# A Toeplitz stage with 8 channels and 16 positions on the partitions, in a gated convolution and attention kernel

## The edit

The partitions of the Toeplitz stage now hold 8 channels x 16 positions, so that one 128 x 128 block-Toeplitz table per 8 channels takes the place of all shifts along an axis. v is projected with tokens on the partitions (`value`, 192 columns; for the other axis from a re-ordered copy `xTr`), and transposes bring it to (position, channel) x tokens (`turn`). A product of a 0/1 selection matrix in bf16 with three bf16 pieces of the coefficients spreads them over the partitions (`table`), and VectorE masks the result to the own channel (`masked`). 48 products of 128 columns do both axes (`product`), their results are transposed back (`back`), summed on VectorE (`added`), multiplied by u on VectorE and GpSimd (`gate`), and `mix` delivers tokens directly, without the 16 transposes at the end. The output bias of the coefficient network is read broadcast to all partitions by one more DMA, and TensorE's first coefficient layer waits for that DMA with the two of its weights. The host lays out Wo and the biases to match. The diff, cut to its core (the removed `uv`, `conv` and `mix` stand above):

```diff
@@ -34,12 +34,11 @@
-CG = 32
-NG = D1 // CG
-HB = P // CG
-HR = H // HB
-TAPS = SHIFTS // 2 + HR
-LAG = HR - 1
+CB = 8
+BLOCKS = D1 // CB
+BB = 4
+CG = BB * CB
+PIECES = 3
 HEADS, HD, KS = 12, 8, 7
 HG = 4
...
-        uh = sb("uh", [P, NG, TOK // HB], where=early)
-        diag = [sb("diag0", [P, NG, HR, TAPS // HR, CG], where=early), sb("diag1", [P, NG, TAPS, CG], where=early)]
-        taps = sb("taps", [P, 2, NG, TAPS], where=early)
-        yT = vw[0:C, 0:HB, :].rearrange("c j n -> c (j n)")
+        vtok = [sb(f"vtok{a}", [P, BLOCKS, H, CB], where=early) for a in range(2)]
+        vT = [sb(f"vT{a}", [P, BLOCKS, P], where=early) for a in range(2)]
+        toep = [sb(f"toep{a}", [P, H, D1], where=early) for a in range(2)]
+        u_sb = sb("u_sb", [P, BLOCKS * P], where=early)
+        conv = [vtok[a][:, :, :, :].rearrange("p g n c -> p (g n c)") for a in range(2)]
+        xTr = u_sb[0:C + 1, 0:TOK]
+        wsum = vT[1][:, :, :].rearrange("p g n -> p (g n)")
+        gated = vT[0][:, :, :].rearrange("p g n -> p (g n)")
+        piece = sb("piece", [P, 2 * D1], BF16, where=early)
+        second = sb("second", [P, 2 * D1], BF16, where=early)
+        sel = sb("sel", [P, SHIFTS, CB], BF16, where=early)
+        whole = xn[0:PIECES * SHIFTS, 0:4, :].rearrange("p t c -> p (t c)")
+        rest = xn[0:PIECES * SHIFTS, 4:8, :].rearrange("p t c -> p (t c)")
...
+            nc.gpsimd.memset(xT[C:C + 1, :], 1.0).then_inc(s_row1, 1)
+            nc.gpsimd.memset(xTr[C:C + 1, :], 1.0).then_inc(s_row1, 1)
-            nc.gpsimd.memset(xT[C:C + 1, :], 1.0).then_inc(s_init, 1)
-            for g in range(NG):
-                build_diag(nc.gpsimd, 1, g).then_inc(s_diag[1], 1)
+            pool.wait_ge(s_ve, 22)
+            pool.wait_ge(s_added, 6)
+            for c in range(CHUNKS):
+                gate(nc.gpsimd, 1, c).then_inc(s_gate[1], 1)
...
+            act.dma_start(ob_sb[:, :, :].rearrange("p a c -> p (a c)"),
+                          obs.unsqueeze(0).to_broadcast([P, 2 * D1])).then_inc(s_rpew, 16)
...
-            for f, (kind, g) in enumerate(UV):
-                act.wait_ge(s_uv, f + 1)
-                base = V_BU if kind == 2 else V_BV
-                act.activation((vh, vw, uh)[kind][:, g, :], bank[f % 6][:, :], ACT.Silu,
-                               bias=vec[:, base + g:base + g + 1]).then_inc(s_uve, 1)
-
-            act.wait_ge(s_mix, 1)
-            for j in range(0, HB, 2):
-                act.activation(natural(j), mixed(j), ACT.Copy).then_inc(s_mixe, 1)
+            def value(n):
+
+                act.wait_ge(s_v, n + 1)
+                a, n0 = (1, 2 * n) if n < 8 else (0, 2 * n - 16)
+                act.activation(vtok[a][:, :, H - 2 - n0:H - n0, :].rearrange("p g n c -> p n g c"),
+                               v_bank[n % 4][:, 0:2 * D1].rearrange("p (n g c) -> p n g c", n=2, g=BLOCKS),
+                               ACT.Silu).then_inc(s_ve, 1)
+
+            def gates(k):
+
+                act.wait_ge(s_v, 17 + k)
+                col = V_BU + (k > 3)
+                act.activation(u_sb[:, k * 512:(k + 1) * 512], v_bank[(16 + k) % 4][:, :], ACT.Silu,
+                               bias=vec[:, col:col + 1]).then_inc(s_ve, 1)
+
+            def turned_out(j):
+
+                act.wait_ge(s_turn, j + 1)
+                act.activation(vT[VT_ORDER[j // 6]][:, BB * (j % 6):BB * (j % 6) + BB, :].rearrange("p g n -> p (g n)"),
+                               turn_bank[j % 2][:, :], ACT.Copy).then_inc(s_turned[j % 2], 1)
+
+            def conv_out(m):
+
+                act.wait_ge(s_toep, m + 1)
+                k = m % 6
+                a = VT_ORDER[m // 6]
+                act.activation(conv_view(a, k), conv_psum(a, k, v_bank[(22 + m) % 4][:, :]), ACT.Copy).then_inc(s_conv[m % 2], 1)
+
+            for n in range(8):
+                value(n)
+            for k in range(8):
+                value(8 + k)
+                if k < 6 and k % 2:
+                    turned_out(k)
+            for k in range(6):
+                gates(k)
+                if k % 2:
+                    turned_out(6 + k)
+            act.activation(preload[:, :], cst[:, K_EPS:K_EPS + 1], ACT.Sqrt)
+            for m in (0, 2, 4):
+                conv_out(m)
+            for k in range(6):
+                if k % 2 == 0:
+                    conv_out(6 + k)
+                act.wait_ge(s_back, BACK_ORDER.index(k) + 1)
+                act.activation(wsum[:, k * 512:(k + 1) * 512], back_bank[k % 4][:, :], ACT.Copy).then_inc(s_wsum, 1)
 
...
                 pe.matmul(rpe_mean[:, 0:2 * SHIFTS], mean_w[:, :], rsq[:, :, :], start=True, stop=True).then_inc(s_rpe_mean, 1)
                 pe.wait_ge(s_rpe_x, 2 * i + 2)
                 if i == 0:
-                    pe.wait_ge(s_rpew, 32)
+                    pe.wait_ge(s_rpew, 48)
                 if i < LAYERS:
                     for a in range(2):
                         mm = pe.matmul(rpe_lin[:, a * SHIFTS:(a + 1) * SHIFTS], lw_sb[:, a, i, :], ry[:, a, :],
-                    for g in range(NG):
-                        for j in range(HB):
-                            s0 = H - 1 - LAG - HR * j
-                            n0 = (a * NG + g) * TAPS
-                            mm = pe.matmul(rpe_lin[CG * j:CG * j + CG, n0:n0 + TAPS], ow_sb[:, a, CG * g:CG * g + CG],
-                                           ry[:, a, s0:s0 + TAPS], start=True, stop=True)
+                    for k in range(PIECES):
+                        mm = pe.matmul(rpe_lin[k * SHIFTS:(k + 1) * SHIFTS, a * D1:(a + 1) * D1], ry[:, a, :], ow_sb[:, a, :],
+                                       start=True, stop=True)
                 mm.then_inc(s_taps_mm, 1)
 
...
+            def value(n):
+
+                if n == 0:
+                    pe.wait_ge(s_uvw, 32)
+                    pe.wait_ge(s_row1, 1)
+                if n < 8:
+                    pe.wait_ge(s_tpe, n // 2 + 1)
+                if n >= 4:
+                    pe.wait_ge(s_ve, n - 3)
+                if n == 8:
+                    pe.wait_ge(s_row1, 2)
+                    pe.wait_ge(s_xTr, CHUNKS)
+                for i in range(2):
+                    k = 2 * (n % 8) + 1 - i
+                    cols = (xT[:, :] if n < 8 else xTr)[:, k * P:(k + 1) * P]
+                    mm = pe.matmul(v_bank[n % 4][:, i * D1:(i + 1) * D1], cols, wv_sb[:, :], start=True, stop=True)
+                mm.then_inc(s_v, 1)
+
+            def gates(k):
+
+                pe.wait_ge(s_ve, 13 + k)
+                to = v_bank[(16 + k) % 4]
+                if k < 4:
+                    mm = pe.matmul(to[:, :], wu_sb[:, 0:P], xT[0:C, k * 512:(k + 1) * 512], start=True, stop=True)
+                else:
+                    for half in range(2):
+                        mm = pe.matmul(to[64 * half:64 * half + 64, :], wu_sb[:, P:D1], half_rows(xT, 8 * (k - 4), half),
+                                       start=True, stop=True)
+                mm.then_inc(s_v, 1)
+
+            def turn(j):
+
+                a = VT_ORDER[j // 6]
+                if j % 6 == 0:
+                    pe.wait_ge(s_ve, 8 + 8 * (j // 6))
+                if j >= 2:
+                    pe.wait_ge(s_turned[j % 2], j // 2)
+                for q in range(BB):
+                    g = BB * (j % 6) + q
+                    mm = pe.transpose(turn_bank[j % 2][:, q * P:(q + 1) * P],
+                                      vtok[a][:, g, :, :].rearrange("p n c -> p (n c)"), ident)
+                mm.then_inc(s_turn, 1)
+
+            def table(k):
+
+                if k == 0:
+                    pe.wait_ge(s_taps, 1)
+                if k >= 2:
+                    pe.wait_ge(s_masked, k - 1)
+                a = VT_ORDER[k // 8]
+                for i in range(2):
+                    n = 2 * (k % 8) + i
+                    mm = pe.matmul(table_bank[k % 2][:, i * D1:(i + 1) * D1],
+                                   sel[0:PIECES * SHIFTS, n:n + H, :].rearrange("s n c -> s (n c)"),
+                                   piece[0:PIECES * SHIFTS, a * D1:(a + 1) * D1], start=True, stop=True)
+                mm.then_inc(s_table, 1)
+
+            def product(m):
+
+                a, k = VT_ORDER[m // 6], m % 6
+                j = 6 * (m // 6) + k
+                if m % 6 == 0:
+                    pe.wait_ge(s_masked, 8 + 8 * (m // 6))
+                pe.wait_ge(s_turned[j % 2], j // 2 + 1)
+                if m < 4:
+                    pe.wait_ge(s_ve, 19 + m)
+                else:
+                    pe.wait_ge(s_conv[m % 2], (m - 4) // 2 + 1)
+                to = v_bank[(22 + m) % 4][:, :].rearrange("p (n q c) -> p n q c", n=H, q=BB)
+                for q in range(BB):
+                    g = BB * k + q
+                    mm = pe.matmul(to[:, :, q, :], vT[a][:, g, :], toep[a][:, :, CB * g:CB * g + CB], start=True, stop=True,
+                                   skip_group_check=True)
+                mm.then_inc(s_toep, 1)
+
+            def back(r):
+
```

(233 more changed lines are left out.)

103 lines of the change are left out of this document (38 added, 65 removed).

## What the kernel has to compute

```python
def rpe_forward(pos, pw, pb, lw, lb, ow, ob):
    x = relu(pos @ pw + pb)
    for i in range(3):
        x = relu(srms(x)) @ lw[i] + lb[i]
    return relu(srms(x)) @ ow + ob

def tno_apply(v, a, axis):               # a Toeplitz product of length 16 along one axis, for each channel
    n = v.shape[axis]
    y = rfft(v, 2 * n, axis=axis); af = rfft(a, 2 * n, axis=axis)
    return irfft(af * y, 2 * n, axis=axis)[:n]

xn = srms(x)
u = silu(xn @ Wu + bu)                   # 96 -> 192
v = silu(xn @ Wv + bv)
a_h, a_w = tno_coeffs(16, r2...), tno_coeffs(16, r1...)   # 32 shifts x 192 channels each, from rpe_forward
out = u * (tno_apply(v, a_h, rows) + tno_apply(v, a_w, columns))
x1 = out @ Wo + bo + x
```

## Where the time went without the edit

| | before |
|---|---|
| median of 3 runs, lowest to highest | 259.43 us, 258.31 to 260.4 |
| the profiled execution: its time, its span | 259.75 us, 257.9 us |
| TensorE matmuls, busy (share of the span) | 227.0 us (88%), 3306 instructions |
| VectorE / ScalarE / GpSimd busy | 137.2 (53%) / 96.2 (37%) / 87.5 us (34%) |
| Toeplitz stage, first `uv` product to first `summed_up` | 24.34 to 95.58 us |
| granted TensorE clock, mean | 0.98 |

### Profiler output for the unedited kernel

The page is one execution under the profiler, slowest core; times in us unless marked ns, Lnnn a source line. Parts: engine busy times, 40 slices in busy tenths (PEclk is TensorE's granted clock), DMA queues, the critical chain, the costliest instruction groups (busy, mean ns, idle before and its releaser), DMA issues.

```text
span 257.9 us, 7929 instructions
## 1 busy us (share of the span) xinstructions
PE 227.0 (88%) x3306; PEld 169.6 (66%) x3306; DVE 137.2 (53%) x652; ACT 96.2 (37%) x184; POOL 87.5 (34%) x84
## 2 busy tenths in 40 slices
PE   1346999999999998799999999999999997169995
PEld 0344433886678753468888897979797976154774
DVE  1391491001110049828586968787778799925001
ACT  2335477000000031436444444444545447066530
POOL 0016599930000000004747454444444444601000
PEclk9999999999999999999999999999999998589999
DMA  6309700000000000011111111101111100000112
GB/s 184 82 7 257 279 3 0 3 3 3 3 5 3 3 0 1 11 31 23 31 22 31 18 34 19 33 16 31 22 29 19 30 12 3 1 3 0 33 30 61
DMA packets 26676, 8.86 MB, mean 34 GB/s; under 512 B 24224, under 2 KB 26224, under 8 KB 26512
## 3 DMA queue, kind: packets, MB, share of 16 engines
q1 hardware_dynamic: 25040, 6.89, 11.6%
q10 hardware_dynamic: 1344, 0.78, 1.2%
q0 software_dynamic: 256, 0.69, 0.8%
HBM read 5.20 MB, written 0.79 MB: 23 GB/s over the span
## 4 chain that ended last, share of the span: by engine, by line
PE 78%; DVE 14%; DMA 3%; ACT 2%; issue 1%; ACTq 1%; DVEq 0%
PE bank L675 10%; PE bank L583 8%; PE bank L591 8%; PE bank L687 8%; PE pair L652 7%; PE bank L705 6%; PE bank L570 4%; PE bank L775 4%; PE bank L785 4%; PE pair L661 4%; DVE xn L899 3%; DMA vaug<-in_ow 3%; PE pair L570 3%; PE pair L599 2%; DVE shown L933 2%; DVE stat L885 2%
## 5 line engine op out<-in xcount | busy, mean ns | idle before, releaser
L364 POOL TENSOR_TENSOR shown<-shown,nm 128x512 f32<-128x512 f32 x48 | 49.9, 1040 | 114.3 <-DVE nm L933 114.3
L933 DVE CUSTOM_DVE_ANT_0 shown<-bank,bias_sb 128x128 f32<-128x128 f32 x192 | 43.9, 283 | 15.3 <-PE bank L675 15.2
L459 ACT ACTIVATE prob<-bank 128x512 f32<-128x512 f32 x48 | 28.6, 597 | 43.9 <-PE bank L687 43.8
L675 PE MATMUL bank<-kc,qm 96*128 96x128 f32 x192 | 32.3, 291 | 0.1
L687 PE MATMUL bank<-cst,shown 128*128 128x128 f32 x192 | 31.0, 285 | 1.4 <-POOL shown L364 1.4
L878 DVE TENSOR_TENSOR uh<-uh,bank 128x512 f32<-128x512 f32 x6 | 4.1, 688 | 48.6 <-PE bank L591 48.6
L675 PEld LDWEIGHTS bank<-kc,qm 96*128 96x128 f32 x192 | 25.3, 190 | 4.0 <-DMA qm<-qc 0.5
L705 PE MATMUL bank<-prob,vaug 128*32 128x32 f32 (+1 forms) x1152 | 21.8, 210 | 5.5 <-DVE x_sb L971 5.3
L652 PE MATMUL pair<-xT,wqk_sb 97*96 97x256 f32 x96 | 24.8, 382 | 0.1
L705 PEld LDWEIGHTS bank<-prob,vaug 128*32 128x32 f32 x1152 | 15.1, 112 | 14.4 <-issue 6.9
L591 PE MATMUL bank<-vw,diag 128*32 128x128 f32 (+3 forms) x912 | 22.3, 257 | 0.0
(11 more groups left out here) (109 smaller groups left out, 326.7 us busy)
## 6 DMA issues: line engine op xcount, KB each, us to landing
qm<-qc SPq DMA_DIRECT2D x96, 24.0 KB
bias_sb<-in_bias SPq DMA_DIRECT2D x1, 1536.0 KB, 10.4
x<-in_x SPq DMA_DIRECT2D x4, 192.0 KB, 5.1
x_sb<-in_x SPq DMA_DIRECT2D x4, 192.0 KB, 7.3
out<-x SPq DMA_DIRECT2D x4, 192.0 KB, 2.1
vaug<-in_lw ACTq DMA_DIRECT2D x1, 384.0 KB, 5.7
wo_sb<-in_wo SPq DMA_DIRECT2D x1, 288.0 KB, 4.7
wqk_sb<-in_wqk POOLq DMA_DIRECT2D x1, 288.0 KB, 5.4
```

Source lines behind the costliest of these rows:

```text
L364: nc.gpsimd.tensor_tensor(shown[u % 3][:, :, :], shown[u % 3][:, :, :], nm[u % 3][:, :].unsqueeze(2).to_broadcast([P, HALF, P]), ALU.subtr ...
L459: act.activation(prob[u % 3][:, :, :, :].rearrange("p h i q -> p (h i q)"), p_t[u % 2][:, :], ACT.Exp).then_inc(p_done, 1)
L675: mm = pe.matmul(p_s[u % 2][:, h * P:(h + 1) * P], qm[1 - p][0:QROWS, g, sh, :, :].rearrange("p i q -> p (i q)"), kc[1 - p][0:QROWS, g, FI ...
L933: last = nc.vector.tensor_tensor_reduce(shown[u % 3][:, h, :], p_s[u % 2][:, h * P:(h + 1) * P], bias_sb[:, g, f * HALF + h, :], 1.0, LEAS ...
```

## Expected

TensorE was taken to bound the stage: 71.2 us before, 49 us of work after, 22 less. About 4 us exposed at the end and 1 for a load, against 2 given back, left 19 us: 240 us, between 233 and 248.

## Timing with the edit

The edit saved 4.8% of the run time.

| | before | after |
|---|---|---|
| median (lowest to highest) | 258.87 us of 4 (258.27 to 260.4) | 249.53 us of 4 (245.55 to 252.91) |
| the profiled execution: its time, its span | 259.75, 257.9 us | 252.91, 251.1 us |
| first residual sum / fourth, start | 95.58 / 98.13 us | 80.36 / 86.24 us |
| first / last residual of the attention, start | 132.7 / 232.7 us | 121.4 / 222.5 us |

The ratio of the times is 0.952, with a 95% interval of 0.945 to 0.958, which is about 12.4 us of 258.87.

The account below looks back on a forecast made before the run.

Parts of the forecast that it names:

- TensorE bounds the stage, so fewer columns are time saved: First projection to first residual sum: 71.2 us, nearly all matmuls; the new stage's TensorE work sums to 22 us less.
- The prices: 49 us of TensorE, 6.5 of them the mix: New stage's products and transposes, priced by rows of the kernel before: 49 us, with 6.5 for the mix's 24 matmuls.
- The copies hide behind TensorE: Between the stage's products: copies at 0.69 us for 512 columns, shared by two engines, are outlasted by each pair of products.
- the forecast's way to a slower kernel: Double-buffered banks: copies and products take turns, 49 us becomes 85, kernel 273 us; chance 0.06 for slower by over 1%.
- A third load in front of the coefficient network costs 1 us: Kernel start: a third load behind the one landing at 9.37 us, awaited by the first layer, adds about 1 us.
- An earlier start gives back 2 us: Stage start: projections begin with the first quarter of the tokens, which gives back about 2 us.
- The last sums, the gates on two engines and a first mix expose about 4 us: Stage end: copies no longer hide; last two sums, gates on two engines and a first mix expose about 4 us.
- What the stage gains, the kernel gains: Behind the stage, unstated: the 19 us left from the stage's sums was taken off the whole kernel's time.

Follow-up runs that it names:

- the first trace: Profiled execution of the changed kernel itself, with no further edit: 252.91 us, span 251.1 us.

## Afterwards

### Why the forecast's direction held and its gain was too large

The forecast was 240 us, between 233 and 248, a gain of 19 us. The measured gain is 12.4 us by the ratio of 0.952, which puts the changed kernel at 246.4 us, inside the range; the median of all four executions, 249.5 us, lies above it. The main cause of the gain is the one forecast: the stage is bound by TensorE, and the new layout takes less of TensorE's time. Of the 6.6 us that are missing, the traces put 5.5 on one step, the end of the stage; the whole times do not confirm that sum.

- **TensorE bounds the stage, so fewer columns are time saved.** Right, and the main cause of the gain. When the 48 products of 128 columns were each done twice, the stretch of the stage up to the last transpose grew by 10.6 us, 0.22 us for each product more, and the kernel took 11 us more (ratio to the kernel before 0.995 and not 0.952). The convolution of before, six times 7.3 us, became products of about 10.8 us, 88 transposes at 0.11 us, the selection products at 0.085 and identity products of 2.2 us, about 25 us in all.
- **The prices: 49 us of TensorE, 6.5 of them the mix.** Near. From the first projection to the last transpose back the forecast had 42.5 us. Two executions took 44.4, of which 0.8 are the coefficients that the sum had left out. The first trace has 46.5: there the first eight projection instructions took 2.90 us and not 1.54, and the coefficients behind them 1.50 and not 0.85. Two fp32 products of 192 columns took 0.67 us, two bf16 ones 0.17. The Trainium skill, "FP8 and Floating Point Precision", section "TensorE Precision Notes", says that true fp32 makes four passes through the array; the trace agrees, by this ratio of about four. The 32 bf16 selection products were forecast at 3.5 us and took 2.7, and that is luck: the forecast took the price of a transpose of 96 columns for each, and by the column the same row would have given 6.2 us.
- **The copies hide behind TensorE.** Right: before the gates, TensorE waited 0.7 us in all for copies and masks (by the waits of the trace), apart from the first projection's wait for the tokens. So the forecast's way to a slower kernel (copies and products in turn, 273 us) did not come about.
- **A third load in front of the coefficient network costs 1 us.** It cost 0.6 in the first trace: landed at 9.97 us, against 9.37. In all traces with the new stage the first layer began at 9.87 to 10.50 us, against 9.51, so 0.4 to 1.0.
- **An earlier start gives back 2 us.** Less, about 1.4 us: the transposes of the tokens in front of it began 0.8 us later (18.75 us and 17.94) and the first projection 0.6 earlier (23.70 and 24.34).
- **The last sums, the gates on two engines and a first mix expose about 4 us.** This step failed. The mix began 6.7 us after the last transpose, and then ran at half clock, so that gates and mix took 16.0 us where the forecast had 4 and 6.5. The cause is twofold, and both parts were isolated. First, GpSimd's first gate took 3.99 us because VectorE worked on gates beside it: made to run with VectorE waiting, it took about 1.1 us and the mix began 3.85 us after the transposes, near the forecast's 4; with all gates on VectorE it began after 3.3 us. Both operands of a gate lie in SBUF, on either engine. The Trainium skill, "SBUF — State Buffer", section "Who interferes with whom", says that a VectorE instruction with two SBUF inputs contends with a GpSimd instruction that reads SBUF, and calls the port pair that they share an exclusive lock. The trace agrees where VectorE's gates were first: GpSimd's gate ended 0.9 us after VectorE's last one, nearly its whole 1.06 us. It agrees less where GpSimd was first: three gates of VectorE and three of GpSimd then took 5.65 us, and strictly one behind the other, at 1.12 and 1.06 us, they would take 6.5. No run moved an operand out of SBUF, so that VectorE's work is the cause is shown, and that its SBUF operands are is not. Second, TensorE had nothing to do in that wait and its granted clock fell from 1.00 to 0.50: with the wait filled by products without use, the clock stayed at 1.00 and the mix took 6.3 us and not 9.1. The Trainium skill, "TensorE: Matmul & The Clock Gate", section "HAM oscillation — how this bites in real kernels", warns that idle gaps bring TensorE back to half rate; the trace agrees, with this fall. The forecast priced the mix from rows of the kernel before at a granted clock of 1.00 and had no term for the clock.
- **What the stage gains, the kernel gains.** That silent step missed too, in part of the executions. Late in the attention TensorE waits 5.3 us in the kernel before and 6.0 in the changed one, and the clock falls to 0.50 in both. In the kernel before it was back at about 228 us and stayed, and the first twelve instructions of the MLP took 5.50 us. In the profiled execution of the changed kernel it was back at about 219 us and fell a second time as the MLP began, and they took 8.79. With that gap filled the clock stayed at 1.00, they took 5.50, and the executions lay within 2.7 us and not 7.4, but the ratio was 0.954. So the late clock cost the profiled execution 5.3 us (2.0 between the attention's first and last residual, 3.3 behind them), and the ratio does not move when it is gone. Why the second fall comes in some executions and not in others stays open.

The wait for the gates and the slow mix are 5.2 to 5.5 us against the forecast in all four traces that leave them as they are (15.7 to 16.0 us). Removing either alone did not lower the whole time. The 3.6 us saved with all gates on VectorE would be a ratio of about 0.938, and the 2.8 us saved with the wait filled one of 0.941 (estimates from 0.952 and the time before); measured were 0.954 (0.948 to 0.960) and 0.956 (0.950 to 0.963). So the two are shown in their stretches of the trace and not in the whole time. Both traced executions had the slow first projections, and the one with all gates on VectorE had the second late fall of the clock too (7.11 us for the MLP's twelve instructions); whether that alone hides the savings, four executions of each can't tell. What sets the spread that is left once the late gap is filled, about 3 us, is only partly known: the stretch up to the last transpose took 44.4 us where the first projections were fast and 46.2 to 47.6 where they were slow (with each product once), so the start can be some 2 us of it.

### What to carry to other kernels

Count TensorE's columns and their kind (fp32 products, transposes, 16-bit products) at prices from the trace, and the gain of a new layout can be told to a few us where TensorE is the bound. Then look at the places where TensorE will now wait. Two engines side by side were not twice as fast there (one gate took 3.99 us and not 1.06), and the wait of 6.7 us cost 2.8 us more, since the mix behind it ran at half clock. A lead at one place of the trace should be followed to the end of the kernel before it is called the gain.

### What the runs showed that was not expected

- The first projections ran at either of two speeds in different executions of the same instructions, 2.90 us (the changed kernel) and 1.54 us (the kernel whose only edit is one more wait of VectorE some 47 us later) for eight of them, while the granted clock reads 1.00 in both stretches. There the durations tell more than the clock's row.
- GpSimd's gate did not get in between three VectorE gates that followed each other (3.99 us), but when it had been first, the gates of both engines were stretched, VectorE's from 1.16 to 1.9 us and GpSimd's from 1.06 to as much as 1.9.
- The granted clock fell twice late in the changed kernel, the second time with the MLP's products beginning: 0.50 from about 209 to 219 us, 1.00 for about 3 us, and 0.50 again until about 229.6, although TensorE was busy from 222.8 on.
- VectorE's gate over strided operands in SBUF took 1.16 us for 512 columns even with GpSimd idle, against 0.69 us for the product of 512 columns with one operand in PSUM in the kernel before. Which of the two differences, strides or PSUM, makes it slower, no run separates.
